# q's norm multiplied into the shifted scores by VectorE, rows duplicated by copies within SBUF, weights in paced pieces, calls and banks ordered anew

## The edit

1. **q's norm.** GpSimd no longer multiplies q by its inverse norm (`normalise` keeps k alone). q is transposed as soon as its rotary parts are joined. A new VectorE call, `scale`, reads the shifted scores from PSUM, multiplies them by q's inverse norm for each row and head and writes the result to `e` in SBUF; ScalarE's exponential then works on `e` in place. The scores' banks are free after `scale`, before the exponential. `norm_r` has three buffers.
2. **Rows.** `rows_in`, `rows_high` and `rows_low` go. TensorE transposes the high and the low part of the projection's input (two transposes for four), ScalarE copies the 128x256 result to `rows`, and 8 or 10 DMAs a step copy rows from there to both halves of `x2` in SBUF.
3. **Weights.** Value and output weights come in 8 pieces, feed-forward weights in 4, and the chunks of the q and k weights in 2 each; each piece is issued once a certain projection is done, where a whole layer's load was issued at once.
4. **Order.** The calls of every engine in a slot and the owners of the four ring banks are ordered anew. k is transposed in the same slot as q; the probabilities of a step are transposed at the start of the slot after; the feed-forward's first matmuls come after the mix and the scores.

```diff
...
 CHAIN = 9
+NORMS = 3
 NVEC = 2 * NCH + 3
...
 
 
 BANKS = 4
-BANK = {"Q": (0, 2,),
-        "K": (3, 0,),
-        "PT": (0, 2,),
-        "MIX": (2, 3, 0, 2,),
+BANK = {"Q": (3, 1,),
+        "K": (0, 3,),
+        "PT": (0, 3,),
+        "MIX": (1, 3, 2, 0,),
         "GATE": (1,),
-        "VALUE": (3,),
-        "OUT": (3,),
-        "U": (2, 0,),
-        "ROWS": (1,),
+        "VALUE": (2,),
+        "OUT": (1,),
+        "U": (0, 3,),
+        "ROWS": (0,),
         "A_QKV": (1,),
-        "A_SCORES": (0,),
-        "A_PT": (2,),
+        "A_SCORES": (1,),
+        "A_PT": (0,),
         "A_MIX": (0,),
-        "A_OUT": (1,),
-        "MEAN": (3,),
-        "VAR": (1,),
-        "SPREAD": (1,),
-        "ATTN": (3,)}
+        "A_OUT": (3,),
+        "MEAN": (2,),
+        "VAR": (2,),
+        "SPREAD": (2,),
+        "ATTN": (2,)}
 
 JOBS = []
...
+        norm_r = sb("norm_r", [P, NORMS, 2 * H])
...
         mixed, values_sb = sb("mixed", [P, 2, PAIRS, P]), sb("values_sb", [P, PAIRS, P])
...
+            def duplicate_rows(n):
+
+                if not valid(n):
+                    return
+                sp.wait_ge(rows_ready.sem, rows_ready.of(n, 1))
+                if n:
+                    sp.wait_ge(ring_filled, filled(("MIX", n - 1, 3)))
+                else:
+                    sp.wait_ge(s_zero, 1)
+                to, this, last = x2[:].bitcast(F32), rows[:, n % 2].bitcast(F32), rows[:, (n - 1) % 2].bitcast(F32)
+                for half in (0, D):
+                    if n % NT:
+                        sp.dma_start(to[half:half + W, 0], last[P - W:P]).then_inc(s_x2, 16)
+                    sp.dma_start(to[half + W:half + 2 * W, 0], this[0:W]).then_inc(s_x2, 16)
+                    for w in range(1, WPT):
+                        sp.dma_start(to[half:half + 2 * W, w], this[W * (w - 1):W * (w + 1)]).then_inc(s_x2, 16)
...
+            def load_pieces(s, c):
+
+                if not valid(s):
+                    return
+                sp.wait_ge(projected.sem, projected.of(s, c + 1))
+                layer = s // NT + 1
+                if (s + 1) // NT + 1 < DEPTH and c % 2 == 0:
+                    load_split((s + 1) // NT + 1, (s + 1) % NT, c // 2)
+                if c == 1 and s % NT == 0 and layer + 1 < DEPTH:
+                    load_rotary(layer + 1)
+                if s < 2:
+                    for k in range(3 * c, 3 * c + 3) if s == 0 else ():
+                        load_output(0, k) if k < WVO_PIECES else load_ffn(0, k - WVO_PIECES)
+                elif s >= LATE:
+                    layer, k = (s - LATE) // NT + 1, (s - LATE) % NT * 4 + c
+                    if layer < DEPTH and k < WVO_PIECES:
+                        load_output(layer, k)
+                    elif layer < DEPTH and k < WVO_PIECES + WF_PIECES:
+                        load_ffn(layer, k - WVO_PIECES)
+                if s == NT and c == 3:
+                    sp.dma_start(aw_sb[:], aw).then_inc(s_aw, 16)
 
             sp.dma_start(x_sb[:], x).then_inc(s_x, 16)
...
             for s in SLOTS:
-                for layer, c in weight_chunks(s):
-                    load_split(layer, c)
-                if s >= 0 and s % NT == 0 and s // NT + 2 < DEPTH:
-                    load_rotary(s // NT + 2)
-                if s == 1:
-                    load_output(0)
-                    load_ffn(0)
-                if s >= 0 and s % NT == 3 and s // NT + 1 < DEPTH:
-                    load_output(s // NT + 1)
-                    load_ffn(s // NT + 1)
-                if s == NT:
-                    sp.dma_start(aw_sb[:], aw).then_inc(s_aw, 16)
+                duplicate_rows(s - 8)
+                load_pieces(s - 6, 0)
+                load_pieces(s - 6, 1)
+                load_pieces(s - 6, 2)
+                load_pieces(s - 6, 3)
             for t in range(NT):
...
-            def normalise(n, g):
+            def normalise(n):
                 if not valid(n):
                     return
 
                 pool.wait_ge(norms_made.sem, norms_made.of(n, CHAIN))
-                pool.wait_ge(joined.sem, joined.of(n, g + 1))
-                v = t1[:, n % 2, g, :].rearrange("p (h d) -> p h d", h=H)
-                nc.gpsimd.tensor_tensor(v, v, norm_r[:, g * H:g * H + H].unsqueeze(2).to_broadcast([P, H, D]),
+                pool.wait_ge(joined.sem, joined.of(n, 2))
+                v = t1[:, n % 2, 1, :].rearrange("p (h d) -> p h d", h=H)
+                nc.gpsimd.tensor_tensor(v, v, norm_r[:, n % NORMS, H:2 * H].unsqueeze(2).to_broadcast([P, H, D]),
                                         ALU.mult).then_inc(normed.sem, 1)
...
             split_low(0, 3)
 
             for s in SLOTS:
+                next_weights_low(s + 1)
+                turn(s + 1, 1)
+                join(s + 1, 1)
+                normalise(s + 1)
+                probabilities(s)
+                next_rotary(s + 2)
                 turn(s + 2, 0)
-                next_weights_low(s + 2)
+                deviations(s - 1)
                 join(s + 2, 0)
-                turn(s + 2, 1)
-                join(s + 2, 1)
-                next_rotary(s + 5)
-                normalise(s + 2, 0)
-                probabilities(s + 1)
-                normalise(s + 2, 1)
-                deviations(s)
 
...
-            def rows_high(n):
+            def rows_out(n):
                 if not valid(n):
                     return
                 job = ("ROWS", n, 0)
-                if n:
-
-                    act.wait_ge(ring_filled, filled(("MIX", n - 1, 3)))
-                evacuate(job, x2_hi[:], quad(job), rows_hi_ready)
+                if n >= 2:
+
+                    act.wait_ge(s_x2, 16 * rows_dmas(n - 1))
+                evacuate(job, rows[:, n % 2], bank_of(job)[:, 0:2 * P].rearrange("p (a b) -> p a b", a=2), rows_ready)
 
             def mixed_out(n, j):
...
                 if not valid(n):
                     return
 
-                act.wait_ge(shifted.sem, shifted.of(n, 2))
-                if n:
-                    act.wait_ge(probs_ready.sem, probs_ready.of(n - 1, 1))
-                nc.scalar.activation(e[:], sc[:].rearrange("p (h k) -> p h k", h=H), ACT.Exp).then_inc(exp_made.sem, 1)
...
                     split_high(layer, c)
-
-            def rows_in(n):
-                if not valid(n):
-                    return
-
-                if n >= NT:
-                    act.wait_ge(xs_ready.sem, xs_ready.of(n - NT, 2))
-                else:
-                    act.wait_ge(s_first, 4 if n else 2)
-                if n:
-                    act.wait_ge(ring_filled, filled(("ROWS", n - 1, 0)))
-                first = input_of(n)[:, P * (n % NT):P * (n % NT) + 2 * W]
-                windows = bass.AP(first.tensor, first.offset, [first.ap[0], [W, WPT], [0, 2], [1, 2 * W]])
-                nc.scalar.activation(x2in[:], windows, ACT.Copy).then_inc(rows_in_ready.sem, 1)
...
             for s in SLOTS:
+                input_high(s + 2)
+                exponentials(s)
+                causal_pT(s + 1)
                 square(s + 2, 0)
-                rows_high(s)
-                causal_pT(s + 1)
                 square(s + 2, 1)
                 copy_out(s + 2, 0)
                 queries(s + 1, 0)
                 queries(s + 1, 1)
+                keys(s + 1, 0)
+                square(s + 2, 2)
                 centred_squares(s - 1)
-                square(s + 2, 2)
+                keys(s + 1, 1)
+                causal_exp(s + 2)
                 probabilities_high(s, 0)
                 probabilities_high(s, 1)
+                causal_qkv(s + 3)
+                square(s + 2, 3)
                 next_weights_high(s + 2)
-                keys(s + 1, 0)
-                square(s + 2, 3)
-                keys(s + 1, 1)
+                causal_mixed(s + 1)
                 copy_out(s + 2, 1)
                 mixed_out(s, 0)
                 mixed_out(s, 1)
-                gelu(s - 1, 0)
                 mixed_out(s, 2)
                 mixed_out(s, 3)
+                gelu(s - 1, 0)
                 gelu(s - 1, 1)
                 gelu(s - 1, 2)
+                values_out(s, 0)
                 warm_exp(s)
-                causal_exp(s + 2)
-                values_out(s, 0)
-                rows_in(s + 1)
-                input_high(s + 3)
                 values_out(s, 1)
-                exponentials(s + 1)
-                causal_qkv(s + 4)
-                causal_mixed(s + 1)
+                rows_out(s + 1)
...
+            def scale(n):
+
+                if not valid(n):
+                    return
+
+                dve.wait_ge(shifted.sem, shifted.of(n, 2))
+                dve.wait_ge(norms_made.sem, norms_made.of(n, CHAIN))
+                if n:
+                    dve.wait_ge(probs_ready.sem, probs_ready.of(n - 1, 1))
+                nc.vector.tensor_tensor(e[:].rearrange("p (s c) k -> p s c k", s=2), sc[:].rearrange("p (s c k) -> p s c k", s=2, c=PAIRS),
```

(203 more changed lines are left out.)

71 lines of the change are left out of this document (38 added, 33 removed).

## What the kernel has to compute

```python
for i in range(6):                                   # on xn, T=512, C=128
    x = attn_layer(shift_tokens(x), ...) + x         # 16 heads of 64, window 32
    x = ffn_layer(shift_tokens(x), ...) + x          # inner width 341

# attn_layer
q, k, v = split(x @ Wqkv)
q = l2norm(q) * qs;  k = l2norm(k) * ksc             # a norm for each row and head
q, k = rotary(q), rotary(k)
sim = 8 * q @ k.T                                    # 32 queries against 64 keys: own and previous window
out = softmax(mask(sim)) @ v @ Wo
# ffn_layer
xn = layernorm(x) * g + b
a, gate = split(xn @ W1 + b1)
return a * gelu(gate) @ W2 + b2
```

## Where the time went without the edit

| | before |
|---|---|
| time, median of 3 (us) | 521.69 (521.24 to 521.76) |
| profiled execution, its own time (us) | 521.69 |
| span of its slowest core (us) | 519.6 |
| spans of all cores (us) | 515.0 to 519.6 |
| TensorE matmul busy (us, share of the span) | 457.4 (88%) |
| VectorE busy | 415.0 (80%) |
| ScalarE busy | 393.9 (76%) |
| GpSimd busy | 368.2 (71%) |
| DMA traffic | 19.53 MB, mean 38 GB/s |

### Its profile

The page is one execution under the profiler, slowest core; times in us unless marked ns, Lnnn a source line. Parts: engine busy times, 40 slices in busy tenths (PEclk is TensorE's granted clock), DMA queues, the critical chain, the costliest instruction groups (busy, mean ns, idle before and its releaser), DMA issues.

```text
span 519.6 us, 16421 instructions; the slowest of 8 cores (515.0 to 519.6 us)
## 1 busy us (share of the span) xinstructions
PE 457.4 (88%) x6478; PEld 382.9 (74%) x6502; DVE 415.0 (80%) x859; ACT 393.9 (76%) x753; POOL 368.2 (71%) x239
## 2 busy tenths in 40 slices
PE   3454799999999999999999999999999999999864
PEld 3243687788887878877888877887888788777754
DVE  2668789989989988999998899889898878764323
ACT  2433667988987988897898888889889878967643
POOL 4777868987788787788778789778876877751000
PEclk9997889999999999999999999999999999999865
DMA  5805200002130002200002200002100000000000
GB/s 173 196 24 145 53 1 23 23 3 57 49 93 3 23 21 85 74 25 0 23 23 82 64 23 23 2 26 81 44 1 3 3 2 3 3 0 3 2 1 21
DMA packets 7563, 19.53 MB, mean 38 GB/s; under 512 B 960, under 2 KB 2368, under 8 KB 6720
## 3 DMA queue, kind: packets, MB, share of 16 engines
q1 hardware_dynamic: 7488, 18.48, 12.3%
HBM read 18.21 MB, written 0.26 MB: 36 GB/s over the span
## 4 chain that ended last, share of the span: by engine, by line
PE 68%; DVE 11%; issue 10%; ACT 5%; POOL 4%; DMA 1%; SPq 0%; POOLq 0%; ACTq 0%; DVEq 0%
PE ring L1060 35%; PE pj L1060 14%; PE sc L1060 10%; PE ring L1093 4%; PE ring L1144 4%; ACT kT L521 3%; DVE t L308 2%; PE ring L1154 1%; DMA wst<-wqk_dram 1%; DVE norm_p L754 1%; DVE norm_a L752 1%; POOL t L445 1%; POOL t L425 1%; DVE xs_lo L931 1%; DVE norm_v L797 1%
## 5 line engine op out<-in xcount | busy, mean ns | idle before, releaser
L425 POOL TENSOR_TENSOR t<-t 128x1024 f32<-128x1024 f32 x48 | 113.7, 2368 | 25.1 <-DVE t L783 24.3
L445 POOL TENSOR_TENSOR t<-t,norm_r 128x1024 f32<-128x1024 f32 x48 | 91.4, 1906 | 41.3 <-DVE norm_r L763 41.3
L507 ACT ACTIVATE sq<-pj 128x512 f32<-128x512 f32 x96 | 58.2, 606 | 64.3 <-PE pj L1060 64.2
L783 DVE TENSOR_TENSOR t<-pj,rot 128x512 f32<-128x512 f32 x96 | 65.6, 684 | 17.6 <-ACT sq L507 16.3
L1060 PE MATMUL pj<-w_hi,xs_hi 128*128 128x512 f32 x96 | 46.8, 487 | 24.2 <-DVE xs_lo L931 15.5
L308 POOL TENSOR_TENSOR t<-raw,rot 128x512 f32<-128x512 f32 x48 | 61.5, 1280 | 2.4 <-ACT raw L516 2.4
L455 POOL TENSOR_TENSOR pn<-e,den 128x1024 f32<-128x1024 f32 x24 | 45.7, 1906 | 17.3 <-DVE den L850 17.3
L521 ACT ACTIVATE mixed<-ring 128x512 f32<-128x512 f32 x96 | 52.7, 613 | 3.2 <-PE ring L1060 3.2
L797 DVE TENSOR_REDUCE norm_v<-sq 128x32 f32<-128x2048 f32 x24 | 54.6, 2277 | 0.4 <-ACT sq L507 0.4
L1060 PE MATMUL ring<-mixed,wvo_sb 128*64 128x128 f32 x768 | 54.5, 285 | 0.0
L1093 PE MATMUL ring<-eye,t 128*128 128x128 f32 x384 | 54.2, 279 | 0.0
(11 more groups left out here) (125 smaller groups left out, 1138.2 us busy)
## 6 DMA issues: line engine op xcount, KB each, us to landing
wst<-wqk_dram SPq DMA_DIRECT2D x24, 256.0 KB, 3.4
wvo_sb<-wvo_dram SPq DMA_DIRECT2D x6, 1024.0 KB, 5.9
wf_sb<-wf_dram SPq DMA_DIRECT2D x6, 537.5 KB, 4.7
qsc_sb<-qsc_dram SPq DMA_DIRECT2D x6, 128.0 KB, 4.9
tab_sb<-tabs_dram SPq DMA_DIRECT2D x1, 512.0 KB, 6.7
mask_sb<-masks_dram SPq DMA_DIRECT2D x1, 384.0 KB, 3.5
aw_sb<-aw_dram SPq DMA_DIRECT2D x1, 256.5 KB, 4.9
x_sb<-x_dram SPq DMA_DIRECT2D x1, 256.0 KB, 2.9
```

The lines of the kernel that those rows point to most:

```text
L425: nc.gpsimd.tensor_tensor(v, v, t2[:, g, :], ALU.add).then_inc(joined.sem, 1)
L445: nc.gpsimd.tensor_tensor(v, v, norm_r[:, g * H:g * H + H].unsqueeze(2).to_broadcast([P, H, D]), ALU.mult).then_inc(normed.sem, 1)
L507: nc.scalar.activation(sq[:, c // 2, h:h + 512], pj[c % 2][:], ACT.Square).then_inc(squared.sem, 1)
L783: last = nc.vector.tensor_tensor(t1[:, n % 2, g, h:h + 512].rearrange("p (h d) -> p h d", h=heads), bank[:].rearrange("p (h d) -> p h d", ...
```

## A guess before measuring

TensorE was taken to bound the steady state. From 521.7 us, 5.3 for two transposes fewer and 8.2 for shorter waits came off and 2 for the drain went on: 510 us, range 502 to 523.

## On the chip

New time over old: 0.9632, so faster.

| | before | after |
|---|---|---|
| time, median (us) | 521.73 (521.24 to 521.88) | 502.51 (501.71 to 504.44) |
| ratio to before | | 0.9632 (0.9612 to 0.9651) |
| span of the profiled execution, slowest core (us) | 519.6 | 502.6 |
| mean span of the eight cores (us) | 517.2 | 497.6 |

A forecast was written before the change was run, and what follows sets the result against it.

The forecast's parts named there:

- the two terms: TensorE's steps: two row transposes fewer give 5.3 us, and less idle time in short waits gives 8.2 us.
- the bound: Steady state: TensorE's matmuls, busy for 95.3 of 100 us, set the length of a step, 18.16 us before.
- Two transposes fewer, 5.3 us: TensorE's chain: two of four row transposes go, 0.22 us in each of 24 steps, 5.3 us off.
- TensorE's short waits, 40% of them: TensorE idles 0.85 us a step; early q transposes and the new order close some 40%, 8.2 us over 24 steps.
- VectorE 0.53 us more in a step: VectorE gains `scale`, about 1.21 us, and loses `rows_low`, 0.68 us: about 16.8 us of work, just under TensorE.
- The drain, 2 us worse: Pipeline's end: `scale` lengthens each softmax by 1.2 us, unhidden there; with the changed order 2 us are added.
- Weights in pieces, given nothing: Loads of weights: the pieces have most of a slot to land, so they were given no gain or loss.
- The other side of the forecast: VectorE, at 95% of the shorter step, becomes the bound; its waits push a step to 18.4 us: 527 us; slower 0.19.

## Review

### Why the forecast held, and where its terms were off

A step is one tile's way through one layer; there are 24, and the drain is the time from the last step's sums of squares to the end. The forecast was 510 us (502 to 523): TensorE bounds the steps, two row transposes fewer give 5.3 us, TensorE's short waits shrink for 8.2 us, the drain loses 2 us. The kernel took 502.5 us, 19.2 less than before, so it came just inside the range, 7.5 us under the forecast.

By phase, as means of the eight cores, the steps gained 14.0 us, where the two terms said 13.5, the drain gained 6.6 us, where a loss of 2 was forecast, and 0.9 us went to a later first step. So the bound and the direction were right, nearly all of the miss is the drain, and the agreement in the steps is partly luck: a usual step gained 1.0 us and not 0.56, which would be 23 us over the steps, and 9 us of it were lost in steps that are longer than the usual one.

**The main cause.** TensorE bounds a step and now works without a gap. A usual step went from 18.15 us with 0.65 us idle to 17.15 us with none; the same view shows 0.35 us less matmul work, of which 0.22 us are the two row transposes (the other 0.13 us is not explained). That much is read from the two traces, and it is behind the 14.0 us of the steps; the drain's 6.6 us come on top. The experiments say what it takes. Without any one of the other parts the new order is worth far less or is a loss, and the copied rows are a loss in the old order:

- The new order with the rows laid out and split as before took 516.3 us. Its usual step is 17.77 us and closes a loop over VectorE, GpSimd and the transposes of k, in which the 0.69 us subtraction for the rows stands.
- The new order with whole loads of weights took 514.3 us, as TensorE stands still while they are on the way.
- The new order with q's norm multiplied by GpSimd took 598.3 us, since TensorE waits 81 us in all for q's product, and its clock falls with the waits.
- The copied rows in the old order took 612.3 us, since the mix waits 70 us in all for them; with q's norm on VectorE as well it was 611.7 us.

Not run were the order without any of the parts (it can't transpose q at its new place without waiting for the norm, which is the 598.3 us), and, in the old order, q's norm on VectorE alone and the pieces of weights alone.

**Two transposes fewer, 5.3 us: right in size.** The row transposes hold TensorE for 0.22 us of each step where they held it for 0.44. But the copies are worth 13.8 us in the new order. Without them TensorE's idle time between 60 and 430 us is 18.5 us on a mean core for 12.2, and half-clock stretches are 24 over the eight cores for 14; the chain of waits there runs over VectorE's subtraction for the rows, which the copies took out.

**TensorE's short waits, 40% of them: too small in a usual step.** The term took the idle time from a mean of 100 us, 0.85 us a step; a usual step had 0.65 us, and all of it went. But part was given back: in four steps TensorE now waits 1.7 us for a deviation that GpSimd computes behind 2.5 us of rotary tables, and after 13 of the 32 such waits of the eight cores the granted clock fell to half (1.2 GHz for 2.4). The kernel after, by 5 us, around such a wait (us, busy us of PE, PEld, DVE, ACT, POOL with instructions; granted clock; share of the DMA engines; GB/s):

```profile
205.00:210.00 5.00, 3.29 (x113) 2.91 (x115) 3.03 (x5) 1.87 (x5) 5.00 (x5) 0.81 0.01 3
210.00:215.00 5.00, 5.00 (x76) 3.96 (x76) 3.84 (x9) 4.44 (x9) 3.04 (x3) 0.85 0.00 0
215.00:220.00 5.00, 5.00 (x45) 4.33 (x42) 4.45 (x11) 4.43 (x9) 2.76 (x2) 1.00 0.07 20
```

Between steps 4 and 19 the gain was 6.5 us, for 15 if every step had gained 1.0. The kernel before had long steps too, 19.5 us wherever GpSimd made the tables, but none at half clock. With the tables moved ahead of GpSimd's product for k the kernel took 497.5 us and had 1 such stretch at half clock over the eight cores where it had 14.

**VectorE 0.53 us more in a step: wrong in sign.** The product cost the 1.21 us that the maximum over the same tile had suggested. But a clamp of 128x32 elements (a step of the norms that bounds the sums of squares from below) fell from 1.29 to 0.21 us, and the 0.68 us subtraction for the rows went, so VectorE has 0.55 us less. Before, VectorE and GpSimd on core 3:

```profile
246.50 1.30 DVE L807 TENSOR_SCALAR norm_v<-norm_v 128x32 f32<-128x32 f32 x1
```

```profile
246.50 1.27 POOL L308 TENSOR_TENSOR t<-raw,rot 128x512 f32<-128x512 f32 x1
```

After, the same two engines on the same core:

```profile
253.91 0.17 DVE L836 TENSOR_SCALAR norm_v<-norm_v 128x32 f32<-128x32 f32 x1
```

```profile
252.19 1.29 POOL L317 TENSOR_TENSOR t<-raw,rot 128x512 f32<-128x512 f32 x1
```

The clamp lasted as long as the product on GpSimd that began with it; with the maximum moved ahead of it, it runs once GpSimd has ended at 253.48 us. Of the 192 clamps of the eight cores 147 took over 0.6 us before and 12 after. The Trainium skill, "SBUF — State Buffer", Terms, says that the two engines share a port pair that one instruction holds until it is done; the 1.30 us beside 1.27 agree.

**The drain, 2 us worse: wrong in sign, and the largest miss.** It got 6.6 us shorter. The product with q's norm does stand in it, for 1.2 us, but up to the last softmax product on GpSimd the drain is 1.4 us shorter all the same, and from there to the end it took 41.0 us before and 34.1 after (slowest cores; 39.7 and 34.5 as means of the eight). The last stretch of either slowest core (columns as above):

```profile
500.00:519.60 19.60, 11.44 (x45) 9.09 (x44) 6.35 (x20) 9.21 (x20) 0.00 (x0) 0.55 0.05 14
```

```profile
482.00:502.60 20.60, 9.65 (x66) 7.57 (x64) 8.39 (x28) 9.11 (x22) 0.55 (x1) 0.89 0.04 13
```

The causal scores of the last tile come at 484.7 us, ahead of the last feed-forward's matmuls (488.7), where they came behind them before (502.3 and 499.6). The clock, 0.89 for 0.55 here, is not most of it. Over the eight cores the last 20 us have a mean clock of 0.70 before and 0.82 after, and at like clocks the gap stays: three cores of the kernel before at 0.82 to 0.84 needed 67.2 to 68.3 us for the drain, two of the kernel after at 0.81 and 0.86 needed 64.3 and 61.9. The drain is 61.6 to 62.3 us in the three other runs of the new order that multiply q's norm on VectorE, whatever the rows, weights and tables, so it goes with the new order; which of the moved calls does it was not tried.

**Weights in pieces, given nothing: wrong.** With whole loads in the new order the kernel took 514.3 us, 11.8 more; TensorE stood idle for 4.9 us within a call on the slowest core, and for up to 6.8 us at a time on others, while 1.5 MB were on the way, and went on 1.3 to 1.5 us after a 16 KB packet of instructions had come, in all 17 gaps of over 2 us. The first steps and those at which a layer's weights load grew: 71.7 us from step 0 to 4, for 68.4. The kernel before lost little to its whole loads (3.7 us a core in gaps without a releaser, 10.1 with whole loads in the new order), so the pieces keep off a loss that comes up with the new order or its copies; which of the two it is was not tried.

**The other side of the forecast,** VectorE as the bound at 527 us, was never near in the kernel after (15.6 of 17.2 us). It counted VectorE's 10% of idle time as waits for TensorE; in those 100 us 4.3 us were, and 3.2 us were waits for ScalarE. But VectorE was the right place to look: with the old path of the rows, and 0.69 us of VectorE's work ahead of the last norms, a loop over VectorE sets a step of 17.77 us.

### What to carry to other kernels

When one engine is near its limit, look at how long its neighbours' loop of dependences is, not only at their busy time: a step here is the longer of TensorE's work (17.15 us) and a loop over VectorE and GpSimd, and a sub-microsecond call placed in that loop can set the time. A part that takes work from an engine may need a new order to be worth anything (612 us without, 502 with it and the other parts), so cost a change of data path by when its result is wanted: ten DMAs issued one after the other are 7.7 to 8.9 us from the first issue to the last landing. Once a step has no idle time, look for the rare step that has: one wait of 1.7 us cost 3.1 us where the clock fell behind it (1.4 us of it in the next step), and moving one call gave 5 us more. And forecast the drain from its own order of calls: it held a third of the gain here.

### What the runs showed of the hardware

- A copy within SBUF of 32 or 64 KB landed 2.0 us after its issue, but the sync queue spent about 0.6 us on each, and over 1 us (up to 2.3) on 6 to 11 of a core's 228.
- TensorE can stand still with no semaphore open while a large load fills the DMA engines (4.89 us, DMA engines over 90% busy for the first part of it), and it went on 1.3 to 1.5 us after a 16 KB instruction packet had come, in all 17 gaps of over 2 us. With pieces of 128 to 135 KB the longest such gap was 3.2 us on the slowest core and 2.4 us or less on the seven others between 60 and 430 us. The Trainium skill, "Runtime: NRT & Kernel Launch", Instruction fetch mechanics, says that an engine's sequencer refills its instructions in 16 KiB blocks over a DMA queue of its own and calls the cost mostly hidden; the packet's size agrees, and here it was not hidden.
- In steps that were otherwise full, the granted clock fell to half behind 13 of 32 waits of TensorE of 1.7 us, and behind none of 32 waits of 0.9 to 1.5 us in the same steps once the tables were moved; one stretch at half began there behind another gap of 1.4 us. With waits of 2.9 us in every step it was 0.91 over 100 us.
- An instruction of VectorE that takes 0.2 us can last 1.3 us beside one of GpSimd. Over both kernels and all cores the later steps of the norms, on 128x32 elements, took 0.16 to 0.20 us by themselves and over 0.6 us in 122 of 126 cases in which they began with at least 0.2 us of a GpSimd instruction still to run. The profile counts that time as busy: VectorE's busy time fell by 17.5 us though in a step it got a product of 1.2 us for a subtraction of 0.7. Which instructions meet is decided by the order alone.
